# Decoder layer with a routed FFN on one core: the norm moved a step ahead, Hankel tables, and a new order inside each step

## The diff under test

1. **Hankel tables.** `krep_dram` and POOL's two instructions go. D is added to one tap per head in SBUF (one column, DVE), the 16 rows go to `taps_dram` (24 KB) and are read back as 128 overlapping windows (`hankel`, in `ycv`); PE reverses them with eight products by a flipped identity (`turn_taps`) in step 0, and ACT moves them into `toep` (`taps_turned`).
2. **Load order.** Each weight has its own semaphore; the left and right weights come right behind x; x of group 1 is asked for ahead of the zero fill of `y_dram`.
3. **The norm one step ahead.** Mean squares, scaling, transposes (into `mb`) and feature copies of the next group are done at the end of a step.
4. **New order in a step**, PE and ACT: left and right products, heads 0 to 7, transposes of x2, gates, heads 8 to 11, votes, heads 12 to 15 (in banks of `tb`, `kb` and `mb`), shared up, out. ACT moves heads 8 to 15 ahead of the square roots of the recurrence. POOL starts with the kv products of heads 8 to 15, behind the four-tap convolution of DVE; xs + xo waits for the second norm.
5. **Selection.** The top six stand in the next step behind the copies of q; the rounds are spread over six places.
6. **Query products** pair the distances d and 8 - d: 15 instructions over the same elements instead of 29, three behind each gated product; DVE takes 22 of the 32 channel halves, as before.
7. The loop over steps 2 and 3 is unrolled.

```diff
@@ over_groups
-    with e.Fori(2, G) as g:
+    for g in range(2, G):
         step(g, g - 1, g - 2)
@@ sync_program
+        e.dma_start(v.taps, v.kpad_in).then_inc(s["taps_in"], 16)
+        e.dma_start(v.d_sb[:], v.d_in.rearrange("o h -> h o")).then_inc(s["taps_in"], 16)
         load_x(0)
...
+        e.dma_start(v.cols[:], v.cols_in).then_inc(s["consts_in"], 16)
+        e.dma_start(v.wlr, v.wlr_in).then_inc(s["w_lr"], 16)
...
+        e.wait_ge(s["taps_s"], 1)
+        e.dma_start(v.taps_dram, v.taps).then_inc(s["taps_out"], 16)
+        e.dma_start(v.wdn, v.wdn_in).then_inc(s["w_down"], 16)
+        e.wait_ge(s["taps_out"], 16)
+        k = v.taps_dram[0:HEADS, 0:1]
+        e.dma_start(v.hankel, bass.AP(k.tensor, k.offset, [[1, P], [KW, HEADS], [1, 2 * P]])).then_inc(s["tables"], 16)
...
+        load_x(1)
         e.wait_ge(s["idn"], 1)
@@ pool_program, step
+            if gt is not None:
+                if gh is not None:
+                    wait(e, s["cvs"], 8 * gh + 8)
+                products(gt, 2)
+                products(gt, 3)
+            if gs is not None:
+                rows_out(gs)
...
                 products(gh, 0)
                 products(gh, 1)
                 wait(e, s["x1_s"], 2 * gh + 2)
+                wait(e, s["x1n_s"], 4 * gh + 4)
@@ act_program, step
+            if not tail:
+                taps_turned(0, (kb[0], kb[1], v.tb[0], v.tb[1]))
+                taps_turned(4, mb)
...
+                if gh + 1 < G:
+                    norm_root(gh + 1)
@@ pe_program, step
+            if head:
+                if not tail:
+                    features(0)
+                e.wait_ge(s["w_lr"], 16)
+                wait(e, s["xT_s"], 4 * gh + 4)
+                for k in range(4):
+                    dense(mb[k][:], v.wlr, (k + 2) % 4 * P, v.xT, "lr_done")
...
+                wait(e, s["x2_s"], 4 * gt + 4)
...
+            if head and tail:
+                for h in range(8, 12):
+                    wait(e, s["gate_s"], 4 * gh + h - 7)
+                    conv(h)
+                wait(e, s["y_s"], 2 * gh)
+            if gs is not None:
...
+                wait(e, s["dve_r"], RDVE * gt)
+                votes_by_expert(gs)
+            if head and tail:
+                wait(e, s["q_s"], 2 * gt + 2)
+                for h in range(12, 15):
+                    conv(h)
...
             if head:
+                if gh + 1 < G:
+                    features(gh + 1)
                 down([(0, 1)], True)
@@ query_products
+        steps.did(e.tensor_tensor(pair_of(lo, d * NB, hop - d * NB, n), pair_of(q, 0, d * NB, n), pair_of(yd, 0, 0, n), ALU.mult))
...
+    for d in range(1, HD // 2):
+        parts += [lambda d=d: both(d, 1), lambda d=d: both(HD - d, 0), lambda: add(0, 0), lambda: add(1, 0)]
@@ dve_program, step
+                    top_six(gs)
...
                 hsteps.did(e.tensor_tensor(i, i, v.cv, ALU.mult))
+                if gs is not None:
+                    votes_in(gs)
+                    rounds(0, 2)
...
+                rounds(2, 3)
...
+                    rounds(3, 4)
...
+                    rounds(4, 6)
...
+            if head and gh + 1 < G:
+                norm_one(gh + 1)
+            if gs is not None:
+                rounds(6 if head else 4, 8 if head else 6)
+                if head:
+                    keep_first()
...
             if head:
+                if gh + 1 < G:
+                    features(gh + 1)
                 residual(0)
             if tail:
+                if not head:
+                    rounds(6, 8)
+                    keep_first()
```

More of the change, by code:

```diff
@@ L247, in col, with conv_bank @@
     return v.cols[0:p, o + k:o + k + 1]
+def conv_bank(v, h, head):
+    if head and h >= 12:
+        return (v.tb[0], v.tb[1], v.kb[1], v.mb[0])[h - 12]
+    return v.mb[h % 4]
 def wait(e, sem, value):
@@ L316, in _ @@
         e.dma_start(yv[:, NBLK, rest:], v.zeros[:, 0:D]).then_inc(s["zero_out"], 16)
-        with e.Fori(1, G) as g:
+        load_ctx(1)
+        for g in range(2, G):
             load_x(g)
@@ L358 @@
 RDVE = 9
-QSTEPS = 1 + 4 * (HD - 1)
+QSTEPS = 2 * HD - 1
+QPART = 3
 PDVE = 17
@@ L409, in step @@
                 if gt is not None:
-                    products(gt, 2)
-                if gt is not None:
                     wait(e, s["x2_s"], 4 * gh)
@@ L535, in step @@
                 e.activation(v.sdA, v.mv[:, 0, :, 1], ACT.Sqrt, bias=v.eps_ln[:]).then_inc(s["sdA_s"], 1)
-            if tail:
+            if tail and not head:
                 for h in range(8):
@@ L547, in step @@
             if tail:
-                for h in range(8, 12):
+                for h in range(8) if head else range(8, 12):
                     conv_out(h)
@@ L562, in step @@
             if tail:
-                for h in range(12, 16):
+                for h in range(8, 16) if head else range(12, 16):
                     conv_out(h)
@@ L712, in votes_by_expert, with turn_taps @@
             last.then_inc(s["vote_tr"], 1)
+        def turn_taps(n0, banks):
+            for n, bank in enumerate(banks):
+                e.matmul(bank[:], v.flip, v.hankel[:, 2 * (n0 + n):2 * (n0 + n) + 2, :], start=True, stop=True).then_inc(s["turned"], 1)
         def step(gh, gt, gs):
@@ L726, in conv, with features @@
                     .then_inc(s["conv_done"], 1)
+            def features(g):
+                wait(e, s["xn_s"], 4 * g + 4)
+                for k in range(2):
+                    transposes(v.xn, k, "x_tr", mb)
+            if head:
[5 more added lines that the diff above has]
+                    dense(mb[k][:], v.wlr, (k + 2) % 4 * P, v.xT, "lr_done")
             if tail:
-                e.wait_ge(s["d_done"], 2)
+                e.wait_ge(s["toep_s"], HEADS // 2)
                 for h in range(4):
+                    if head:
+                        wait(e, s["right_s"] if h < 2 else s["left_s"], 2 * gh + h % 2 + 1)
                     conv(h)
@@ L774, in step @@
                     dense(mb[k][:], v.wg, k * P, v.cv, "gates_done")
-            if tail:
+            if head and tail:
+                for h in range(8, 12):
+                    wait(e, s["gate_s"], 4 * gh + h - 7)
+                    conv(h)
+                wait(e, s["y_s"], 2 * gh)
+            if gs is not None:
+                if not head:
+                    wait(e, s["y_s"], 2 * gt + 2)
+                wait(e, s["dve_r"], RDVE * gt)
[3 more added lines that the diff above has]
+                for h in range(12, 15):
+                    conv(h)
+                wait(e, s["conv_evac"], HEADS * gt + 9)
+                conv(15)
+            elif tail:
                 for h in range(12, 16):
-                    if head:
-                        wait(e, s["gate_s"], 4 * gh + h - 11)
-                    else:
-                        wait(e, s["conv_evac"], HEADS * gt + h - 3)
+                    wait(e, s["conv_evac"], HEADS * gt + h - 3)
                     conv(h)
@@ L783, in step @@
                 for f in range(2):
-                    shared_up(gs, f, [(s["conv_evac"], HEADS * gt + 13 + 2 * f + k) for k in range(2)])
+                    banks_free = (16, 10, 11, 12) if head else (13, 14, 15, 16)
+                    shared_up(gs, f, [(s["conv_evac"], HEADS * gt + banks_free[2 * f + k]) for k in range(2)])
             if head:
@@ L1075, in step @@
                 if not tail:
-                    e.wait_ge(s["consts_in"], 16 * 4)
-                for k in range(2):
-                    wait(e, s["x_tr"], 2 * gh + k + 1)
-                    feature_copy(k, "norm1", "xT_s")
-                if not tail:
+                    e.wait_ge(s["consts_in"], 16 * 3)
+                    features(0)
                     e.wait_ge(s["lru_s"], 4)
@@ L1086, in step @@
                     e.tensor_scalar(v.lru[:, 0], v.lru[:, 0], LRU_C, None, ALU.mult).then_inc(s["lru_s"], 1)
-            if gs is not None:
-                votes_in(gs)
-                rounds(0, 4)
+            if gs is not None and not head:
+                top_six(gs)
             if head:
@@ L1109, in step @@
             if gs is not None:
-                rounds(4, 8)
-                keep_first()
+                if head:
+                    top_six(gs)
+                else:
+                    votes_in(gs)
+                    rounds(0, 4)
             if head:
```

285 lines of the change are left out of this document (145 added, 140 removed).

## The program it belongs to

```
x1  = left * RG_LRU(conv4(xn @ right_W)) @ out_W + x        xn = rmsnorm(x); left = gelu(xn @ left_W)
a   = x1 + gelu(x1n @ up1) * (x1n @ up2) @ down             x1n = rmsnorm(x1)
x2  = layernorm(x + a)
kv[i,j,h,l] = ctx[h,i,l] * ctx[h,j,l]                       16 heads of 8 channels
o[j,h,l] = sum_i q[i,h,l] * (causal_conv(kv, ssm_kernel[h]) + D[h] * kv)[i,j,h,l]     q = x2
x3  = layernorm(x2 + o)
y   = sum over the top 6 of 64 experts (64 tokens each at most) of p * expert(x3)  +  shared_ffn(x3)
out = layernorm(x3 + y)
```

## The kernel as it stood

| | us |
|---|---|
| median of 3 runs | 668.96 (667.96 to 676.25) |
| the profiled execution | 671.55 |
| its span | 669.9 |
| PE busy | 522.3 (78%) |
| DVE busy | 373.4 (56%) |
| POOL busy | 277.8 (41%) |
| ACT busy | 212.7 (32%) |

### One profiled run, no edit

One profiled execution on the slowest core, in us unless ns is written; L12 is line 12 of the kernel. 1 busy time (PEld: TensorE's weight loads), 2 busy tenths in 40 slices (PEclk: granted clock), 3 DMA queues, 4 the chain that ended last, 5 costly groups with the idle time before them and its releaser, 6 DMA issues.

```text
span 669.9 us, 7127 instructions
## 1 busy us (share of the span) xinstructions
PE 522.3 (78%) x2181; PEld 313.8 (47%) x2181; DVE 373.4 (56%) x850; ACT 212.7 (32%) x431; POOL 277.8 (41%) x340
## 2 busy tenths in 40 slices
PE   5863699975986987996887998948779887779075
PEld 2322349543466543566543468615345433334065
DVE  2357224553968983967985766995753212123037
ACT  4350232452124472315472314311203221213024
POOL 1029301537505437503545701690036455457500
PEclk9795699986998988999998999968979988889579
DMA  8996100100001101001200000886229999975596
GB/s 300 173 362 264 33 0 1 32 1 31 0 1 39 32 1 31 1 32 40 96 0 0 0 31 35 265 238 186 97 55 274 314 300 290 303 239 66 55 380 247
DMA packets 30702, 81.17 MB, mean 121 GB/s; under 512 B 3248, under 2 KB 16048, under 8 KB 30544
## 3 DMA queue, kind: packets, MB, share of 16 engines
q1 hardware_dynamic: 23328, 66.48, 30.9%
q0 software_dynamic: 7344, 14.32, 9.3%
HBM read 62.80 MB, written 21.13 MB: 125 GB/s over the span
## 4 chain that ended last, share of the span: by engine, by line
PE 49%; DVE 27%; issue 11%; DMA 5%; ACT 5%; SPq 1%; DVEq 0%; ACTq 0%; POOLq 0%
PE mb L677 15%; PE kb L840 6%; PE mb L920 5%; PE kb L939 4%; PE kb L705 4%; DMA y_dram<-cregion,y_all 3%; DVE first L1037 3%; DVE cand L1039 3%; PE kb L803 3%; DVE hregion L1015 2%; DVE cregion L980 2%; DMA wregion<-in_w_down_dram 2%; DVE cregion L975 2%; PE mb L960 2%; PE tb L960 1%
## 5 line engine op out<-in xcount | busy, mean ns | idle before, releaser
L677 PE MATMUL mb<-hregion,wregion 128*128 128x512 f32 x320 | 155.3, 645 | 16.6 <-DVE hregion L1020 5.4
L677 PEld LDWEIGHTS mb<-hregion,wregion 128*128 128x128 f32 x320 | 65.3, 208 | 99.5 <-issue 85.7
L397 POOL TENSOR_TENSOR cregion<-ctxT 128x256 f32<-128x256 f32 (+7 forms) x128 | 68.4, 568 | 77.9 <-PE mb L725 77.9
L463 POOL DMA_INDIRECT y_dram<-cregion,y_all x32 | 50.3, 1573 | 44.3 <-DVE cregion L1309 40.2
L1309 DVE TENSOR_SCALAR cregion<-kb,prob 128x256 f32<-128x256 f32 x32 | 15.5, 484 | 77.5 <-issue 67.2
L840 PE MATMUL kb<-wregion,hregion 128*128 128x256 f32 x192 | 43.7, 382 | 5.2 <-DVE hregion L1168 5.2
L588 ACT ACTIVATE hregion<-mb,cols 128x512 f32<-128x512 f32 x24 | 16.5, 687 | 92.5 <-PE mb L677 92.5
L454 POOL DMA_INDIRECT hregion<-rows_dram,idx_all x32 | 31.3, 978 | 32.1 <-DVE idx_all L1283 19.0
L1168 DVE SCALAR_TENSOR_TENSOR hregion<-mb,cols,hregion 128x512 f32<-128x512 f32 x24 | 17.9, 746 | 43.9 <-PE mb L677 43.9
L840 PEld LDWEIGHTS kb<-wregion,hregion 128*128 128x128 f32 x192 | 35.7, 190 | 13.0 <-DVE hregion L1168 4.6
L980 POOL TENSOR_TENSOR cregion<-cregion 128x280 f32<-128x280 f32 (+6 forms) x56 | 40.6, 725 | 2.2
(11 more groups left out here) (186 smaller groups left out, 1000.3 us busy)
## 6 DMA issues: line engine op xcount, KB each, us to landing
hregion<-in_w_experts_dram SPq DMA_DIRECT2D x12, 704.0 KB
wregion<-in_w_experts_dram SPq DMA_DIRECT2D x11, 704.0 KB
y_dram<-zeros SPq DMA_DIRECT2D x4, 1536.0 KB, 14.4
hregion<-in_w_experts_down_dram SPq DMA_DIRECT2D x12, 352.0 KB
cregion<-in_w_experts_dram SPq DMA_DIRECT2D x6, 704.0 KB
wregion<-y_dram SPq DMA_DIRECT2D x8, 512.0 KB, 6.6
hregion<-y_dram SPq DMA_DIRECT2D x8, 512.0 KB, 14.0
wregion<-in_w_experts_down_dram SPq DMA_DIRECT2D x11, 352.0 KB
```

The costliest lines, as they stand in the source:

```text
L397: last = e.tensor_tensor(v.kv[:, hb % 2, :, :, DOFF[d] * NB:DOFF[d] * NB + n], cx[:, :, :, 0:n], cx[:, :, :, d * NB:d * NB + n], ALU.mult)
L463: e.indirect_dma_start(out=v.y_dram[:, :], out_offset=bass.IndirectOffsetOnAxis(ap=v.y_all[:, p:p + 1], axis=0), in_=v.dout[:, r, :], in_o ...
L677: last = e.matmul(bank, w[:, c, n0:n0 + P], rhs[:, c, :], start=(c == 0), stop=(c == C - 1))
```

## Forecast, written ahead of the run

The prediction took PE's order of work plus 14 to 15 us of waits to bound steps 1 to 3, DVE step 4. Its terms, -15.2 - 5.4 - 17.0 - 7.3 = -44.9 us, gave a 624 us median, range 608 to 648.

## Timing with the edit

Change in run time: -5.6%.

The changed kernel took 636.52 us (630.78 to 642.95, 4 runs) where the kernel before took 672.55 (667.96 to 676.25, 4 runs) in the same session; the ratio is 0.9439, with a 95% interval of 0.9324 to 0.9554. The forecast was 624 with 608 to 648. A later session gave 637.96 against 674.65, ratio 0.9446 (0.9383 to 0.9508). Sign and range held; the gain is 36 us where the sum of terms said 45.

What follows compares the result with a forecast made beforehand.

Steps and rivals of the forecast that it cites:

- Step 0: First step: separate weight waits 2.7 us, recurrence 11.5 and tables 2 gained, transposes 1.0 lost; -15.2 us.
- the 11.5: Recurrence on DVE in the first step: without POOL's two table instructions a 14.8 us stretch becomes 3.3.
- Step 1: Second step: out 3.7 us earlier, second norm 1.8, query products 0.9, minus 1.0 for transposes; -5.4 us.
- the query products: DVE: 14 fewer instructions at 0.18 us, 2.6 us a group, of which 0.9 counted in the second step.
- Step 2: Third step: out 9.1 us earlier, norm 1.4, query products 1.0, minus 3.0 at the end; -8.5 us.
- Step 3: Fourth step: forecast the same as the third for its equal length and sums; -8.5 us.
- I keep it: Top six on DVE: the 0.3 us mask was assumed still to stand 2.86 us beside POOL's bias sum.
- rival A: DVE becomes the bound of the third and fourth steps, losing 18 us of gain: 642 us; chance 0.14.
- out's 9.1: Third and fourth steps: out starts 38.3 us after the last down product instead of 47.4.
- Step 4: Last step, DVE alone: search rounds moved 3.3 us, fewer query instructions 2.6, further small terms; -7.3 us.
- Rival C: Expert stage: the weight stream sets its end, so the last step's gain is given back: 631 us; chance 0.10.
- Rival B: Port lock: DVE stands while POOL runs; half of POOL's 134.4 us on DVE's chain, +67: 691 us; chance 0.04.

Runs made afterwards that it cites:

- norm_back: The changed kernel with the first norm and its transposes back at the start of steps 1 to 3; 661.61 us, ratio 0.977 to the kernel before.
- query_unpaired: The changed kernel with the query products of before, 29 instructions a group on DVE instead of 15; 646.67 us, ratio 0.960 to the kernel before.

## Looking back

### Why the prediction was right, and where its sum was off

**Step 0: -15.2 forecast, -17.4 and -12.9 in the two pairs of profiles.** The size and out near 48 (45.7) held; the split did not. Less of it is the tables' than the prediction said: 4 us; the rest of the 11.5 comes with the earlier start. Before, POOL's two table instructions held DVE for 7.5 us and the two bias sums behind them for 4.0. The table cost nothing, neither as it landed nor by ACT's copies: PE waits 5.18 us at out, and the profile puts that down to ACT, but the copies end at 45.00, the recurrence at 45.61 and out starts at 45.71, so the recurrence is what ends the wait. The 2 us for a higher clock at out did not come in full: out took 5.25 and 5.76 us, against 6.62 and 5.46 before.

**Step 1: -5.4 forecast, -2.7 and +3.3 measured.** Out at 35.8 us into the step was forecast at 35.3 (3.7 before the 39.0), and it waits 3.71 us for the recurrence there. The term that failed is the query products: their saving of 14 x 0.18 us went into contention with POOL, and PE waits 3.50 us at down (2.04 and 2.08 in the two profiles of before). On top, the clock fell behind the waits of 3 to 4 us in four of the six profiles with the same work in this step. The prediction had no term for the clock in this step.

**Step 2: -8.5 forecast, -9.2 and -7.6. Step 3: -8.5 forecast, -6.1 and -5.9.** Out at 38.4 in step 2 (38.3 forecast), 42.5 in step 3. "I keep it" was said of the mask's 2.86 us; it became 5.16 and 8.45, because POOL's bias sums and kv products now follow the store without a gap. In step 2 it was hidden, and that out met the forecast there is partly luck: the mask cost 2.3 us more, and the copies of q ended at 15.1 us into the step instead of 16.9. In step 3 out was only 3.7 us earlier than before, where it had stood at 46.2 and not at 47.3 as in step 2; the part behind out, forecast 0.6 us longer, was 2.4 shorter and hid some of the loss. Out waiting for DVE beyond 42 us was the sign that the prediction gave for being wrong, and rival A its name: it came true in step 3 alone and by half a microsecond, and cost some 2.5 us, not 18. The prediction charged the norm ahead 1.0 us and folded its worth into out's 9.1; norm_back, with out at 48.5 us into both steps, shows that without it nothing of the 9.1 is left in this order.

**Step 4: -7.3 forecast, -7.0 to the router's end, -6.8 for the stage.** Right.

**Last stage: 0 forecast, +6.4 and then 0.** No run shows work of the change there, though a cost of a few us is not excluded. Rival C as priced, 7 us in every execution, is not borne out: 171.2 us again behind a shorter step 4.

**Rival B** was given its price by half of POOL's 134 us. The mechanism is there, but it strikes one pending instruction (5 to 11 us), which cost a step 3 to 6 us, and it decides by order, not by POOL's sum. The Trainium skill (SBUF — State Buffer, section Who interferes with whom) has the lock as exclusive for an instruction's length; the runs agree and show more: where POOL's instructions follow each other without a gap, the pending DVE instruction can stand for many of them, not for one. Its 60 ns of overhead for a DVE instruction (Perfetto Trace Analysis, section Optimizing Scalar/DVE Operations), against the prediction's 0.18 us, would have put the pairing at 0.8 us a group. The same section says that the latency in a profile is about twice the overhead, which makes an estimate of 1.7; measured were 1.5, beside POOL.

**Sum: -36 instead of -45.** In the first pair of profiles the missing us are the last stage (6.4), step 1 (2.7) and step 3 (2.4), less what steps 0 and 2 gave more. In the second (-33.7) they are step 1 (8.7), step 3 (2.6) and step 0 (2.3), and the last stage gives 3.3 back. Step 3's part and the query products' in step 1 are the change's own; the rest differs from execution to execution.

### What to carry to other kernels

Before moving work past a POOL instruction, look at what POOL runs back to back, and which single DVE instruction will be pending when that run begins: put there the ones that cost least, or a wait on DVE's progress ahead of the run. Work shared between DVE and POOL on SBUF operands should be measured once with DVE alone; here POOL's third of the products, 72 us of POOL, spared DVE 3.4 us. And a norm that opens a step is worth moving ahead even where it is only 1 us of products, since here the waits on both sides of it went with it (5.4 us in step 2), and the lower clock behind them (2.6 us).

### What was not expected of the hardware

A DVE instruction caught at the start of POOL's run (0.3 us ahead of it, or 1.2 us behind) stood 2.8, 5.2, 8.5 and 10.9 us where 1, 2, 10 and 16 instructions of the run went ahead of it, whatever its own form (one operand or two). But one that begins among the kv products of 0.43 us each waits for only about one of them (1.12 us for 0.67), and the two engines then take turns.

Nor does DVE always need a gap. In step 0 of the kernel before, POOL's second table instruction, the two bias sums and the kv products follow each other without one, and DVE gets in behind each of the first three:

```profile
50.48 4.82 POOL L388 TENSOR_TENSOR wregion<-wregion,cregion 128x2048 f32<-128x2048 f32 x1
55.27 2.78 POOL L407 TENSOR_TENSOR hregion<-hregion,outb 128x1024 f32<-128x1024 f32 x1
```

```profile
50.88 4.98 DVE L1130 TENSOR_TENSOR hregion<-hregion 128x512 f32<-128x512 f32 x1
55.89 3.24 DVE L1132 TENSOR_TENSOR_SCAN hregion<-hregion 128x512 f32<-128x512 f32 x1
```

The mask in step 2 of norm_back (5.16 us) and in step 3 of query_unpaired (5.12 us) got in behind the second bias sum although the kv products followed at once, where in step 3 of the changed kernel eight of them went ahead of it. What decides whether DVE is let in between two instructions of POOL was not settled.
